# Summing softmax weights by fours: two tensor-engine sums a unit in place of four, with a second addition on the vector engine

## The edit

The four pairs of a unit are still made on GpSimd. The vector engine adds two pairs into one, in four calls of two instructions a unit, at the ends of steps 6 and 7 (first half of the unit's keys) and of steps 2 and 3 of the next unit (second half). PE sums over the keys twice a unit, at the ends of steps 0 and 3 of the next unit, where it did so four times, at the ends of steps 6, 7, 1 and 3. The waits that free `pair` buffers follow.

```diff
-            def sum_up(n, kp):
-                pe.wait_ge(s_pair, 4 * n + kp + 1)
-                if kp == 0 and n:
+            def sum_up(n, kq):
+                pe.wait_ge(s_quad, HPG * (2 * n + kq + 1))
+                if kq == 0 and n:
                     pe.wait_ge(s_rec, QT * n)
                 for j in range(HPG):
-                    last = pe.matmul(sums[32 * j:32 * j + 32, :], ones[:, :], pair[(4 * n + kp) % 3][:, j, :], start=(kp == 0), stop=(kp == 3))
+                    last = pe.matmul(sums[32 * j:32 * j + 32, :], ones[:, :], pair[(4 * n + 2 * kq) % 3][:, j, :], start=(kq == 0), stop=(kq == 1))
                 last.then_inc(s_sum, 1)
...
-                    if n < UNITS and k >= 6:
-                        sum_up(n, k - 6)
-                    if n and k in (1, 3):
-                        sum_up(n - 1, k // 2 + 2)
+                    if n and k in (0, 3):
+                        sum_up(n - 1, k // 3)
...
             def pair_up(n, kp):
                 pool.wait_ge(s_exp, HPG * (STEPS * n + 2 * kp + 2))
-                if 4 * n + kp >= 3:
-                    pool.wait_ge(s_sum, 4 * n + kp - 2)
+                of = 4 * n + kp - 3
+                if of >= 0 and of % 2:
+                    pool.wait_ge(s_quad, HPG * (of // 2 + 1))
+                elif of >= 0:
+                    pool.wait_ge(s_sum, of // 2 + 1)
...
+            def add_pairs(n, kq, half):
+                first = 4 * n + 2 * kq
+                dve.wait_ge(s_pair, first + 2)
+                for j in (2 * half, 2 * half + 1):
+                    dve.tensor_tensor(pair[first % 3][:, j, :], pair[first % 3][:, j, :], pair[(first + 1) % 3][:, j, :], ALU.add).then_inc(s_quad, 1)
...
-                    dve.wait_ge(s_sum, 4 * (n + 1))
+                    dve.wait_ge(s_sum, 2 * (n + 1))
...
                     if n and k in (4, 5):
                         reciprocal(n - 1, 2 * (k - 4) + 1)
+                    if n and k in (2, 3):
+                        add_pairs(n - 1, 1, k - 2)
+                    if n < UNITS and k >= 6:
+                        add_pairs(n, 0, k - 6)
```

More of the change, by code:

```diff
@@ L492, in attend @@
         s_flat, s_exp, s_w = sem("flat_ready"), sem("weights_ready"), sem("values_weighed")
-        s_pair, s_sum, s_rec = sem("weights_paired"), sem("weights_summed"), sem("reciprocal_ready")
+        s_pair, s_quad, s_sum, s_rec = sem("weights_paired"), sem("weights_by_four"), sem("weights_summed"), sem("reciprocal_ready")
         s_ou, s_on, s_ot = sem("out_copied"), sem("out_normalised"), sem("o_t_ready")
```

## What the kernel has to compute

```python
q = (x @ q_w + q_b).reshape(B, LQ, H, HD).transpose(0, 2, 1, 3)     # 4, 16, 512, 32
k = (encoder_hidden_states @ k_w + k_b).reshape(B, LK, H, HD).transpose(0, 2, 1, 3)
v = (encoder_hidden_states @ v_w + v_b).reshape(B, LK, H, HD).transpose(0, 2, 1, 3)
scores = jnp.einsum('bhqd,bhkd->bhqk', q, k) * scale
scores = jnp.where(mask, scores, mask_value)
attn = jax.nn.softmax(scores, axis=-1)
out = jnp.einsum('bhqk,bhkd->bhqd', attn, v)
```

## The kernel as it stood

| what | value |
|---|---|
| median of 3 runs | 4888.9 us (4885.88 to 4891.43) |
| profiled execution, its own time | 4891.4 us |
| its span in the trace | 4889.4 us |
| PE matmul busy, whole span | 4336.1 us, 89% |
| DVE busy, whole span | 2996.7 us, 61% |
| PE busy between 780 and 860 us (first attention) | 76.54 of 80 us, clock 1.00 |
| DVE busy there | 63.70 of 80 us |
| ACT and POOL busy there | 59.26 and 55.18 of 80 us |

### Profiler output for the unedited kernel

The page is one execution under the profiler, slowest core; times in us unless marked ns, Lnnn a source line. Parts: engine busy times, 40 slices in busy tenths (PEclk is TensorE's granted clock), DMA queues, the critical chain, the costliest instruction groups (busy, mean ns, idle before and its releaser), DMA issues. The chain is left out here.

```text
span 4889.4 us, 74839 instructions
## 1 busy us (share of the span) xinstructions
PE 4336.1 (89%) x27888; PEld 2741.4 (56%) x27888; DVE 2996.7 (61%) x4451; ACT 2392.3 (49%) x3721; POOL 2015.5 (41%) x1795
## 2 busy tenths in 40 slices
PE   8998799987998699986998799999999688898987
PEld 7887444435886444435887577777777532333332
DVE  2113477744555577744553588888888568677772
ACT  2112377762322377762222588888888432333222
POOL 2112577764443577764443320101000266566662
PEclk9999799998999899998999899999999897998988
DMA  5442433312222433312222311112010310111111
GB/s 213 162 151 108 131 93 105 104 37 98 93 91 68 126 102 105 97 44 93 92 94 74 125 37 44 35 33 62 26 32 26 117 43 26 35 54 42 61 35 52
DMA packets 214446, 387.10 MB, mean 79 GB/s; under 512 B 34704, under 2 KB 78608, under 8 KB 206896
## 3 DMA queue, kind: packets, MB, share of 16 engines
q1 hardware_dynamic: 214064, 381.88, 24.4%
HBM read 278.99 MB, written 102.76 MB: 78 GB/s over the span
## 5 line engine op out<-in xcount | busy, mean ns | idle before, releaser
L740 DVE CUSTOM_DVE_ANT_0 at_unused<-at_score,at_mask 128x1024 f32<-128x1024 f32 x512 | 606.7, 1215 | 293.4 <-PE at_score L566 236.3
L721 ACT ACTIVATE at_probs_t<-at_flat,at_key_bias 128x512 f32<-128x512 f32 x1024 | 648.3, 684 | 266.8 <-PE at_flat L584 252.8
L652 POOL TENSOR_TENSOR at_pair<-at_probs_t 128x512 f32<-128x512 f32 x512 | 641.4, 1285 | 163.0 <-ACT at_probs_t L721 152.2
L1077 DVE CUSTOM_DVE_ANT_0 at_probs<-at_score,at_mask 128x1024 f32<-128x1024 f32 x512 | 617.3, 1220 | 108.5 <-PE at_score L917 82.3
L932 PE MATMUL at_half<-at_ident,at_probs 128*128 128x128 f32 x4096 | 569.4, 283 | 58.3 <-issue 44.0
L1036 ACT ACTIVATE at_probs<-at_probs,at_low 128x1024 f32<-128x1024 f32 x512 | 594.2, 1161 | 0.2 <-DVE at_low L1077 0.2
L932 PEld LDWEIGHTS at_half<-at_ident,at_probs 128*128 128x128 f32 x4096 | 453.4, 144 | 186.2 <-DVE at_probs_t L1067 93.7
L584 PE MATMUL at_flat<-at_q_st,at_k_st 128*128 128x512 f32 x1024 | 423.2, 454 | 31.3 <-ACT at_probs_t L721 17.9
L2298 POOL TENSOR_TENSOR mix_y<-mix_r_t,mix_state 128x512 f32<-128x512 f32 x256 | 328.1, 1286 | 248.2 <-DVE mix_state L2465 199.2
L1032 ACT COPY at_probs_t<-at_half 128x512 f32<-128x512 f32 x608 | 347.8, 589 | 166.5 <-PE at_half L932 159.6
L584 PEld LDWEIGHTS at_flat<-at_q_st,at_k_st 128*128 128x128 f32 x1024 | 173.3, 188 | 380.6 <-ACT at_probs_t L721 225.9
(11 more groups left out here) (298 smaller groups left out, 8420.4 us busy)
## 6 DMA issues: line engine op xcount, KB each, us to landing
at_k_st<-spill_k SPq DMA_DIRECT2D x384, 128.0 KB, 2.6
at_q_st<-spill_q SPq DMA_DIRECT2D x576, 64.0 KB, 2.3
ff_w_fc<-in_w_fc SPq DMA_DIRECT2D x128, 256.0 KB, 2.7
ff_w_pr<-in_w_pr SPq DMA_DIRECT2D x128, 256.0 KB, 3.0
mix_w_big<-in_m_big SPq DMA_DIRECT2D x31, 1024.0 KB, 4.8
spill_k<-kv_k_hi SPq DMA_DIRECT2D x72, 256.0 KB, 2.0
spill_k<-kv_k_lo SPq DMA_DIRECT2D x72, 256.0 KB, 2.3
spill_v<-kv_v_st SPq DMA_DIRECT2D x72, 256.0 KB, 2.0
```

What stands on the lines that cost most here:

```text
L652: last = pool.tensor_tensor(pair[(4 * n + kp) % 3][:, j, :], probs_t[2 * kp % 4][:, j, :], probs_t[(2 * kp + 1) % 4][:, j, :], ALU.add)
L721: act.activation(probs_t[k % 4][:, j, :], flat[j % 2][:, :], ACT.Exp, bias=key_bias[:, col:col + 1], scale=-1.0).then_inc(s_exp, 1)
L740: dve.tensor_tensor_reduce(out=unused[t % 2][:, :], in0=buffer(n, t)[:, :], in1=mask[b % 2][:, :], scale=1.0, scalar=3.0e38, op0=ALU.add, ...
L1077: dve.tensor_tensor_reduce(out=probs[t % RING][:, :], in0=score[:, t % 2, :], in1=mask[b % 2][:, t // HPG, :], scale=1.0, scalar=3.0e38, o ...
```

## Measured

Run time went up by 3.2%.

The kernel after the change takes 5048.8 us (median of 4 runs, 5044.7 to 5055.0) against 4890.2 us before: 1.032 times the time, interval 1.0306 to 1.0333, so 158.6 us more. The profiled execution took 5051.3 us, its span 5049.5 us.

What follows compares the result with a forecast made beforehand. PE was taken to set the pace, busy 76.5 of 80 us. Wait less savings, 4.75 - 1.72 - 0.3 = 2.7 us a unit over 28 units, added 76 us to 4890.2: forecast 4965 us, range 4910 to 5020.

Steps and rivals of the forecast that it cites:

- A sum costs 0.86 us, so two fewer save 1.72 us a unit: PE's steps in the first two layers' attention: 4.23 us with a sum, 3.37 without; two fewer give back 1.72 us a unit.
- The second sum waits at step 3, 4.4 to 5.1 us: End of step 3: PE waits for additions behind DVE's maxima and shift, released at 818.9 to 819.6 us; 4.4 to 5.1 us a unit.
- The call at step 2: DVE's two additions, 1.4 to 1.7 us, find 0.97 us idle and push step 3 back by 0.4 to 0.8 us.
- GpSimd's fourth pair starts later but in time for VectorE: The fourth pair starts at step 0's sum, with the time of two steps before DVE wants it; no cost given.
- 0.3 us a unit comes back at step 4: Step 4: DVE no longer lags there, so about 0.3 us a unit comes back.
- Net 2.7 us a unit over 28 units, 76 us: Wait less savings, 4.75 - 1.72 - 0.3, in the 28 units with a unit before and after: 76 us more.
- The first and last units: The first and last units of a layer were to about cancel, adding nothing to the net.
- The strongest way to the other side: DVE reaches its second call early, PE does not wait: 2.0 us a unit saved, about 4825 us; faster by over 0.2%: 0.10.

## Looking back

### Why the prediction had the direction and half the size

The main cause: after the change TensorE, which runs its instructions in order, stands at the second sum of each unit of eight steps (a sum is the matmul of the added weights against ones), at step 3, for additions that VectorE reaches only after two maxima and the shift; VectorE then stands for scores that lie behind that sum. Step 3 grew from 4.22 to 7.90 us on the mean. Moving only that sum behind those scores, with VectorE's order kept, took 92 of the 158.6 us back (4957.1 us). Moving VectorE's last call of two additions ahead of step 3's maxima took 78 us back (4971.2 us). In neither run did an addition itself become cheaper (934 and 1107 ns each, against 899 with the change, in the same stretch).

- **A sum costs 0.86 us, so two fewer save 1.72 us a unit.** Right: steps 1, 6 and 7 became 2.58 us shorter together, and step 0 took one sum.
- **The second sum waits at step 3, 4.4 to 5.1 us.** Right in place, too large in size: the shortest step 3 of the thirteen units was 7.24 us, 3.0 us over the 4.22 before. The call of two additions at step 3 took 1.28 us, not 1.4 to 1.7, since GpSimd had just ended its pair, and the shift's first instruction took 0.18 us in place of 0.94. The call at step 2 was forecast to push step 3 back by 0.4 to 0.8 us; it did not, as step 2 had become longer and 1.13 us of VectorE's idle time was left after the call.
- **GpSimd's fourth pair starts later but in time for VectorE.** This is the step that failed. It holds for VectorE, but ScalarE wants that pair read before it overwrites its weights at step 2, and that was given no cost. Step 2 grew from 3.36 to 4.73 us. With a fourth pair buffer it was 3.36 again.
- **No term stood for VectorE's calls at steps 6 and 7.** The call at step 6 meets GpSimd's third pair: the call took 2.38 us in place of 1.28, and the pair 5.96 in place of 5.0. TensorE lost 1.04 us at step 0, in most units because ScalarE waits there until that pair has been read (1.23 us), in the others because of late maxima.
- **No term stood for the clock.** After the wait TensorE was granted 0.58 of full speed in one 4 us stretch, with the sum at 1.93 us in place of 1.04. Between the shortest and the mean value lie 0.66 us at step 3 and 0.69 at step 4; about 1.3 us a unit is my estimate of the clock from that. No run changed the clock alone.
- **0.3 us a unit comes back at step 4.** Where the clock held, step 4 took 4.28 us against 4.47, 0.2 us; on the mean it took 4.97 with the clock lost.
- **Net 2.7 us a unit over 28 units, 76 us.** It was 4.92 us a unit, 138 us in 28 units. The wait was 1.7 us smaller than forecast, and the missing terms were 1.4, 1.0 and 1.3 us. The first and last units did not cancel either: from the last shift to the last reciprocal of the second layer the kernel took 59.9 us in place of 53.5, with the late fourth pair and the additions in the open.

So the direction came from the mechanism that was forecast, but some of the errors cancelled by luck. The late fourth pair, which was given no cost, also kept GpSimd from adding beside VectorE's calls at steps 2 and 3. With a fourth pair buffer alone step 2 was short, but these calls took 2.80 and 2.40 us, TensorE's wait at the sum grew to 5.99 us in the unit read, and the kernel took 5109.7 us.

The strongest way to the other side, no wait at all and 4825 us, is ruled out by the runs. With a fourth buffer and VectorE's calls at steps 2 and 3 one step earlier, the waits at these steps went and the time was 4902.1 us, 1.001 times the time before (1.000 to 1.002). VectorE was then busy 78.05 of 80 us, and TensorE lost the 1.72 us saved again: 1.06 us at step 0, where ScalarE waits for GpSimd's third pair, and 0.63 at step 4, where TensorE waits for maxima. So most of the loss is a matter of place, but no gain was found behind it: the work that TensorE lost would sit on an engine that has no room for it at these prices. How much of that price is GpSimd's interference was not isolated by a run. The kernel before with eight additions a unit put in at the same places, of tiles that nobody reads, took 5041.8 us, so their place in VectorE's line is dear even when nobody waits for the result. They met GpSimd's additions more often there (1371 ns each against 899), so this does not divide the 158.6 us.

### What to carry to other kernels

When work moves to another engine, look up not only whether that engine has idle time but where in its line the result comes, and whether the engine that waits for the result holds back something the first one needs next: two waits in series cost more than either row suggests. When a buffer is handed on later, list every reader and writer of what feeds it, not only the next consumer; here the pair's late start held back the engine that refills the pair's sources. And price an addition at what it takes beside the engines that will then be running.

### What the runs showed of the hardware

VectorE's addition of two 128x512 fp32 tiles in SBUF took 0.68 us with no GpSimd addition beside it, two in a row 1.28 us, and 1.29 beside GpSimd's memset. Beside GpSimd's own additions the two engines took turns. These are single instructions of the change's call at step 6, VectorE's and then GpSimd's:

```profile
823.16 0.69 DVE L758 TENSOR_TENSOR at_pair<-at_pair 128x512 f32<-128x512 f32 x1
823.77 1.78 DVE L758 TENSOR_TENSOR at_pair<-at_pair 128x512 f32<-128x512 f32 x1
```

```profile
821.99 1.29 POOL L655 TENSOR_TENSOR at_pair<-at_probs_t 128x512 f32<-128x512 f32 x1
823.23 1.77 POOL L655 TENSOR_TENSOR at_pair<-at_probs_t 128x512 f32<-128x512 f32 x1
824.96 1.74 POOL L655 TENSOR_TENSOR at_pair<-at_probs_t 128x512 f32<-128x512 f32 x1
```

They end in turn: GpSimd at 823.28, VectorE at 823.85, GpSimd at 825.00, VectorE at 825.55, GpSimd at 826.70. An addition of VectorE cost 0.69 us or 1.78 us here, and a mean such as the 937 ns over the whole span mixes such prices. The Trainium skill's page "SBUF — State Buffer", section "SBUF: two separate sides", puts this down to a port pair that the two engines share when a VectorE instruction has two SBUF inputs and the GpSimd one reads SBUF: the one that starts first holds it for its whole instruction, and the other waits. The traces agree, in which pairs of instructions slow down and in the turns.

Small instructions are hit hardest for their size. The two that make the shift have 128x16 elements and took 0.18 and 0.19 us at their shortest. Before the change, in the unit where GpSimd began a pair at 814.50 us with additions of 1.25 us, they started at 814.87 and 815.85 and ended at 815.81 and 817.08, right where GpSimd's first and second addition ended by that spacing (815.75 and 817.00). After the change the second of them took 1.14 us and ended at 844.71, with GpSimd's pair ending at 844.66. The reading that each waits for GpSimd's running instruction is inferred from these times; no run isolated it.
